# Selective scan stage: in four of sixteen states the product with the C row moves from VectorE to GpSimd

## The chip, the cores and the metric

The kernel runs on one core of a Trainium2 chip. A core has TensorE (PE) for matrix products, VectorE (DVE), ScalarE (ACT), GpSimd (POOL) and a queue that issues transfers (SP). Each engine works through its own instructions in the order in which they are written. An instruction that waits on a semaphore holds back everything behind it on its engine. The metric is the device time of one execution in microseconds (us), lower is better; times of the kernel before and of the changed kernel are medians of several runs.

## The reference, cut to what matters

The program is a decoder of two layers on 16 sequences of 128 steps with 256 channels. The change touches one of its stages, the selective scan (`_L1_attn_ref`, S6), where each channel carries 16 states:

```python
dt = jnp.einsum('bld,ed->ble', hidden_states, dt_w)
A = -jnp.exp(A_log)
delta = jax.nn.softplus(dt + dt_proj_bias)
def step(h, inp):
    delta_t, B_t, C_t, x_t = inp
    dA = jnp.exp(delta_t[..., None] * A)
    h = h * dA + (delta_t * x_t)[..., None] * B_t[:, None, :]
    y_t = jnp.einsum('bdn,bn->bd', h, C_t)
    return (h, y_t)
...
out = jax.nn.relu(y @ out_proj_weight.T + out_proj_bias)
out = out + D * hidden_states
```

For each of the 16 states n the kernel needs four things: the decay exp(delta A_n), the input u = delta x B_n, the recurrence h over time, and the product h C_n, which is summed over the states into y.

## The kernel before, in words

Channels lie on the 128 partitions, in two halves (CH = 2). The 16 sequences are taken in four quarters of four sequences (NG = 4, GB = 4), so a row of a quarter has GT = 512 columns and a tile of both halves 1024. The scan block of `stage_s6` runs 64 units, unit k being quarter k // 16 and state n = k % 16. Per unit:

- TensorE spreads the B row of state n over all partitions into `b_bank` (`spread_b`, L1333), and the C row into `c_bank` (`spread_c`, L1340); both are picked out of `parts` by a column of `eye`. Then it adds the product of the unit into `y_bank` with two matmuls against the identity (`sum_states`, L1349).
- ScalarE makes the decay, two Exp into one of two PSUM tiles `decay` (L1400), and copies the B row from `b_bank` to `b_rows` (`keep_b`, L1391).
- GpSimd multiplies u = `dx` times the B row (L1420), into a ring of four tiles `u`.
- VectorE runs the scan over 1024 columns into `h` (L1448), and multiplies `h` with the C row in `c_bank` into `hc` (L1455), both of two buffers.

Once per quarter, ScalarE copies y out of its bank (`keep_y`, L1381) in state 1 of the next quarter, TensorE projects it in two parts into `b_bank` in states 4 and 6 (`project`, L1356), ScalarE applies Relu (`relu`, L1386), and VectorE writes the result in state 9 (`finish`, L1437).

The order on each engine is written out by hand. In unit k TensorE spreads the B row of unit k + 3 (which needs the copy of the one before it out of the single `b_bank`), then projects if it is state 4 or 6 (after the copy of that B row), then spreads the C row of unit k + 1 (after the product of unit k), then sums unit k (after the same product). ScalarE makes the decay of unit k (after scan k - 2), then copies the B row of unit k + 2, then does the Relu of the state before. So ScalarE's decays stand behind copies which wait for TensorE, and TensorE's B rows stand behind sums which wait for VectorE.

## Time and profile before

| what | value |
|---|---|
| time, median of 3 runs (lowest to highest) | 1838.32 us (1837.63 to 1850.64) |
| the profiled execution: its own time, its span | 1837.21 us, 1835.4 us |
| busy in the span: PE, DVE, ACT, POOL | 1367.7, 1125.3, 714.9, 759.8 us |
| scan block, 957 to 1212 us: PE, DVE, ACT, POOL busy | 206.0, 232.2, 125.0, 151.7 of 255 us |
| L1448 scan (DVE), 64 times | 146.1 us, 2283 ns each |
| L1455 product with C (DVE), 64 times | 78.1 us, 1221 ns each |
| L1420 u (POOL), 64 times | 151.5 us, 2370 ns each |
| L1349 sums (PE), 256 passes | 135.9 us |
| L1400 decay (ACT), 128 times | 82.4 us, 680 ns each |

The stages run one behind the other with a barrier between them, so the busy shares of the whole span say little about this stage: its own stretch has to be cut out. In it VectorE is busy nine tenths of the time. A timeline row gives the start, the duration, the engine, the line and the tiles, and in brackets how long the engine had been idle before and what ended that.

### The profile page before, as it was taken

The numbers are of one execution on the slowest core, as the hardware profiler recorded it, in microseconds if no ns is written. First come the engines' busy times: TensorE is split into PE (matmuls) and PEld (weight loads), VectorE is DVE, ScalarE is ACT, GpSimd is POOL, SyncE is SP. The second block draws the span as 40 slices with busy tenths as digits, with TensorE's granted clock in tenths as the row PEclk, the third lists the DMA queues.
The fourth block names the chain that finished last, engine by engine and source line by source line (L and its number), as shares of the span: only waits on it lengthen the run. The fifth ranks groups of instructions, "written<-read, shape, count | busy, mean of one in ns | idle before, by whom it ended". The sixth has DMA issues, their size and how long they took to land. (4 is left out here: it accounts for less than half of the span.)

```text
span 1835.4 us, 21228 instructions
## 1 busy us (share of the span) xinstructions
PE 1367.7 (75%) x6760; PEld 1044.9 (57%) x6760; DVE 1125.3 (61%) x1532; ACT 714.9 (39%) x1542; POOL 759.8 (41%) x623
## 2 busy tenths in 40 slices
PE   4999999999994002400677878859249999999997
PEld 3888888888883001100522323338237888888886
DVE  5444444444446997879839999977984333333333
ACT  3344444444442323475455545424124333323221
POOL 2323333233210761348026666557933434344422
PEclk8999999999995555755879999989659999999999
DMA  6222012200000002000000000010020011010001
GB/s 188 65 47 47 9 38 46 46 0 0 0 0 0 0 0 83 1 0 0 13 0 1 0 1 1 0 47 2 0 83 11 4 44 36 12 48 1 1 1 47
DMA packets 38224, 42.31 MB, mean 23 GB/s; under 512 B 4880, under 2 KB 34496, under 8 KB 38016
## 3 DMA queue, kind: packets, MB, share of 16 engines
q1 hardware_dynamic: 38144, 41.30, 8.1%
q8 instruction: 43, 0.70, 0.2%
q14 instruction: 37, 0.30, 0.1%
HBM read 39.19 MB, written 2.10 MB: 22 GB/s over the span
## 5 line engine op out<-in xcount | busy, mean ns | idle before, releaser
L1921 POOL TENSOR_TENSOR moe_hidden_rest<-moe_hidden,moe_hidden_head 128x512 fp32r<-128x512 f32 x100 | 129.8, 1298 | 279.0 <-ACT moe_hidden_head L1862 279.0
L360 POOL TENSOR_TENSOR attn_probs<-attn_probs,attn_inverse_sums 128x512 f32<-128x512 f32 x64 | 66.7, 1042 | 351.9 <-DVE attn_inverse_sums L514 351.9
L2035 DVE TENSOR_TENSOR moe_scaled<-moe_silu,moe_value_bank 128x512 f32<-128x512 f32 x88 | 60.6, 688 | 237.4 <-PE moe_value_bank L1761 234.7
L1420 POOL TENSOR_TENSOR s_u<-s_dx,s_b_rows 128x1024 f32<-128x1024 f32 x64 | 151.5, 2370 | 89.2 <-ACT s_b_rows L1391 89.2
L1886 ACT ACTIVATE moe_silu<-moe_gate_bank 128x512 f32<-128x512 f32 x100 | 59.8, 598 | 303.1 <-PE moe_gate_bank L1761 303.1
L1448 DVE TENSOR_TENSOR_SCAN s_h<-s_decay,s_u 128x1024 f32<-128x1024 f32 x64 | 146.1, 2283 | 8.2 <-ACT s_decay L1400 8.1
L1349 PE MATMUL s_y_bank<-s_hc,all_ident 128*128 128x512 f32 x256 | 135.9, 656 | 2.5 <-ACT s_y L1381 1.4
L558 ACT ACTIVATE attn_probs<-attn_s_bank,attn_neg_max 128x128 f32<-128x128 f32 x256 | 90.6, 366 | 66.8 <-DVE attn_neg_max L507 66.8
L531 ACT ACTIVATE attn_probs_turned<-attn_t_bank 128x512 f32<-128x512 f32 x64 | 38.2, 597 | 164.5 <-PE attn_t_bank L398 164.5
L842 PE MATMUL ffn_back<-all_ident,all_y 128*128 128x128 f32 x32 | 7.2, 418 | 123.4 <-PEq L69 123.4
L500 DVE TENSOR_SCALAR attn_keys<-attn_k_bank,attn_bk 128x512 f32<-128x512 f32 x64 | 48.1, 751 | 72.6 <-PE attn_k_bank L379 72.6
L1400 ACT ACTIVATE s_decay<-s_delta,s_a 128x508 f32<-128x508 f32 x128 | 82.4, 680 | 6.6 <-DVE s_h L1448 6.6
L507 DVE TENSOR_REDUCE attn_neg_max<-attn_s_bank 128x4 f32<-128x512 f32 x64 | 44.3, 692 | 65.3 <-PE attn_s_bank L444 63.6
L1455 DVE TENSOR_TENSOR s_hc<-s_h,s_c_bank 128x1024 f32<-128x1024 f32 x64 | 78.1, 1221 | 6.4 <-DVE s_h L1448 3.5
L421 PE MATMUL attn_v_bank<-attn_weight_head,attn_xh 128*128 128x256 f32 x256 | 78.2, 306 | 5.1 <-PEq L69 5.1
L1053 PE MATMUL ffn_turn_bank<-all_identb,ffn_q 128*128 128x128 bf16 x128 | 11.2, 237 | 93.6 <-DVE ffn_q L1000 93.6
L1759 PE MATMUL moe_gate_bank<-moe_xh,moe_weight_head 128*128 128x512 f32 x200 | 79.5, 397 | 1.6 <-issue 1.6
L1759 PE MATMUL moe_y_bank<-moe_hidden_head,moe_weight_head 128*128 128x512 f32 x200 | 79.1, 395 | 1.3 <-POOL moe_hidden_rest L1921 0.8
L1760 PE MATMUL moe_gate_bank<-moe_xh,moe_weight_rest 128*128 128x512 f32 x200 | 79.4, 397 | 0.0
L1761 PE MATMUL moe_y_bank<-moe_hidden_rest,moe_weight_head 128*128 128x512 f32 x200 | 78.8, 394 | 0.0
L1760 PE MATMUL moe_y_bank<-moe_hidden_head,moe_weight_rest 128*128 128x512 f32 x200 | 78.8, 394 | 0.0
L1761 PE MATMUL moe_gate_bank<-moe_xl,moe_weight_head 128*128 128x512 f32 x200 | 78.4, 392 | 0.0
(319 smaller groups left out, 4221.7 us busy)
## 6 DMA issues: line engine op xcount, KB each, us to landing
moe_raw<-in_moe_gate SPq DMA_DIRECT2D x5, 640.0 KB, 4.1
moe_raw<-in_moe_value SPq DMA_DIRECT2D x5, 640.0 KB, 5.4
moe_raw<-in_moe_down SPq DMA_DIRECT2D x5, 640.0 KB, 7.6
all_x<-in_x SPq DMA_DIRECT2D x4, 512.0 KB, 5.5
all_y<-in_ctx SPq DMA_DIRECT2D x1, 2048.0 KB, 12.7
attn_codes<-in_L_attn_wq_codes SPq DMA_DIRECT2D x8, 256.0 KB, 2.6
attn_scales<-in_L_attn_wq_scales SPq DMA_DIRECT2D x32, 64.0 KB, 3.4
attn_codes<-in_L_attn_wk_codes SPq DMA_DIRECT2D x8, 256.0 KB, 3.8
```

The source lines that it names most:

```text
L360: nc.gpsimd.tensor_tensor(PR[:, j, :, :], PR[:, j, :, :], RS[:, j, :].unsqueeze(2).to_broadcast([P, GB, T]), ALU.mult).then_inc(probs_made, 1)
L421: nc.tensor.matmul(v_bank[:, k * PW:(k + 1) * PW], XH[:, c, b, :], WH[:, w, 4 + c, :], start=c == 0, stop=False)
L558: last = nc.scalar.activation(PR[:, j, b, :], s_bank[:, b * T:(b + 1) * T], ACT.Exp, bias=NM[:, j, b:b + 1], accum_out=SM[:, j, b:b + 1])
L1349: last = nc.tensor.matmul(y_bank[:, c, :], ident[:, :], hc[:, n % 2, c, :], start=n == 0, stop=n == STATES - 1)
L1400: last = nc.scalar.activation(decay[k % 2][:, c, :].rearrange("p (b t) -> p b t", b=GB)[:, :, 1:T], delta[:, c, GB * g:GB * g + GB, 1:T], ...
L1420: nc.gpsimd.tensor_tensor(u[:, n % RING, :, :].rearrange("p c (b t) -> p c b t", b=GB), dx[:, :, GB * g:GB * g + GB, :], b_rows[:, k % (2 ...
L1448: nc.vector.tensor_tensor_scan(h[:, n % 2, :, :].rearrange("p c t -> p (c t)"), decay[k % 2][:, :, :].rearrange("p c t -> p (c t)"), u[:, ...
L1455: nc.vector.tensor_tensor(hc[:, n % 2, :, :], h[:, n % 2, :, :], c_bank[:, :].unsqueeze(1).to_broadcast([P, CH, GT]), ALU.mult).then_inc(w ...
L1759: nc.tensor.matmul(out, a_head, b_head, start=first, stop=False)
L1760: nc.tensor.matmul(out, a_rest, b_head, start=False, stop=False)
L1761: return nc.tensor.matmul(out, a_head, b_rest, start=False, stop=last)
L1921: nc.gpsimd.tensor_tensor(HL[:, r, :], hidden[:, r, :], HH[:, r, :].bitcast(F32), ALU.subtract).then_inc(hl_made, 1)
```

## The change

The set `POOLED` names the states 2, 5, 10 and 13. In these, `h` times the C row is made by GpSimd (`weigh`) into a new tile `hc_pool`, and VectorE leaves its product out. GpSimd takes the C row from `c_rows`: TensorE spreads it through `b_bank` directly behind the B row of the same unit, three units ahead, and ScalarE copies it there directly behind that B row. `h` has four buffers in place of two. TensorE adds a pooled unit's product one unit later, behind the next unit's sum, and spreads no C row into `c_bank` for it. On GpSimd the product of unit k comes behind u of unit k + 3.

```diff
+        POOLED = (2, 5, 10, 13)
-        h, hc = (s.sb(n, [P, 2, CH, GT]) for n in ("h", "hc"))
+        h, hc = s.sb("h", [P, 4, CH, GT]), s.sb("hc", [P, 2, CH, GT])
+        hc_pool, c_rows = s.sb("hc_pool", [P, CH, GT]), s.sb("c_rows", [P, 2, GT])
...
                     nc.tensor.matmul(b_bank[:, :], eye[:, n:n + 1].to_broadcast([2 * BC, P]),
                                      parts[:, g * GT:(g + 1) * GT], start=True, stop=True).then_inc(b_made, 1)
+                    if on_pool(k):
+                        pe.wait_ge(b_kept, rows_before(k) + 1)
+                        nc.tensor.matmul(b_bank[:, :], eye[:, STATES + n:STATES + n + 1].to_broadcast([2 * BC, P]),
+                                         parts[:, g * GT:(g + 1) * GT], start=True, stop=True).then_inc(b_made, 1)
...
-                    pe.wait_ge(weighed, k + 1)
+                    product_done(pe, k)
                     for c in range(CH):
-                        last = nc.tensor.matmul(y_bank[:, c, :], ident[:, :], hc[:, n % 2, c, :],
+                        source = hc_pool[:, c, :] if on_pool(k) else hc[:, n % 2, c, :]
+                        last = nc.tensor.matmul(y_bank[:, c, :], ident[:, :], source,
...
                     if k + AHEAD < UNITS:
-                        spread_b(k + AHEAD)
+                        spread_rows(k + AHEAD)
                     if g and n in O_STEP:
-                        pe.wait_ge(b_kept, k + AHEAD + 1)
+                        pe.wait_ge(b_kept, rows_before(k + AHEAD + 1))
                         project(g - 1, O_STEP.index(n), b_bank)
-                    if k + 1 < UNITS:
+                    if k + 1 < UNITS and not on_pool(k + 1):
                         spread_c(k + 1)
-                    sum_states(k)
+                    if not on_pool(k):
+                        sum_states(k)
+                    if k and on_pool(k - 1):
+                        sum_states(k - 1)
...
                     nc.scalar.activation(b_rows[:, k % (2 * RING), :], b_bank[:, :], ACT.Copy).then_inc(b_kept, 1)
+                    if on_pool(k):
+                        act.wait_ge(b_made, rows_before(k) + 2)
+                        wait(act, pooled, on_pool_before(k) - 1)
+                        nc.scalar.activation(c_rows[:, on_pool_before(k) % 2, :], b_bank[:, :],
+                                             ACT.Copy).then_inc(b_kept, 1)
...
+                def weigh(k):
+                    pool.wait_ge(scanned, k + 1)
+                    pool.wait_ge(b_kept, rows_before(k) + 2)
+                    if on_pool_before(k):
+                        pool.wait_ge(y_made, sums_before(last_on_pool(k)) + 1)
+                    nc.gpsimd.tensor_tensor(hc_pool[:, :, :], h[:, k % 4, :, :],
+                                            c_rows[:, on_pool_before(k) % 2, :].unsqueeze(1).to_broadcast([P, CH, GT]),
+                                            ALU.mult).then_inc(pooled, 1)
+
+                for k in range(UNITS + RING - 1):
+                    if k < UNITS:
+                        product(k)
+                    if k >= RING - 1 and on_pool(k - RING + 1):
+                        weigh(k - RING + 1)
...
-                    wait(dve, weighed, k - 1)
+                    product_done(dve, k - 4)
...
-                    nc.vector.tensor_tensor(hc[:, n % 2, :, :], h[:, n % 2, :, :],
-                                            c_bank[:, :].unsqueeze(1).to_broadcast([P, CH, GT]),
-                                            ALU.mult).then_inc(weighed, 1)
+                    if not on_pool(k):
...
+                        nc.vector.tensor_tensor(hc[:, n % 2, :, :], h[:, k % 4, :, :],
+                                                c_bank[:, :].unsqueeze(1).to_broadcast([P, CH, GT]),
+                                                ALU.mult).then_inc(weighed, 1)
```

Two places on TensorE show the new order. The first is in the second quarter, from the B row that is spread in state 3 to the sum of state 4. Before (L1333 is a B row, L1340 a C row, L1349 a sum, L1356 a projection):

```order
L1333 MATMUL s_b_bank<-s_bc_parts,s_eye 128x512
L1340 MATMUL s_c_bank<-s_bc_parts,s_eye 128x512
L1349 MATMUL s_y_bank<-s_hc,all_ident 128x512 x2
L1333 MATMUL s_b_bank<-s_bc_parts,s_eye 128x512
L1356 MATMUL s_b_bank<-s_y,s_out_proj_turned 128x512 x2
L1340 MATMUL s_c_bank<-s_bc_parts,s_eye 128x512
L1349 MATMUL s_y_bank<-s_hc,all_ident 128x512 x2
```

The same stretch in the changed kernel (L1365 is a B row, L1376 a C row, L1386 a sum, L1393 a projection):

```order
L1365 MATMUL s_b_bank<-s_bc_parts,s_eye 128x512
L1376 MATMUL s_c_bank<-s_bc_parts,s_eye 128x512
L1386 MATMUL s_y_bank<-s_hc,all_ident 128x512 x2
L1386 MATMUL s_y_bank<-s_hc_pool,all_ident 128x512 x2
L1365 MATMUL s_b_bank<-s_bc_parts,s_eye 128x512
L1393 MATMUL s_b_bank<-s_y,s_out_proj_turned 128x512 x2
L1386 MATMUL s_y_bank<-s_hc,all_ident 128x512 x2
```

The sum of the pooled state 2 now stands behind the sum of state 3 and ahead of the B row of state 7 and of the projection; the C row of state 5 is gone from this place.

The second place is in the same quarter, from the second projection to the sum of state 7. Before:

```order
L1356 MATMUL s_b_bank<-s_y,s_out_proj_turned 128x512 x2
L1340 MATMUL s_c_bank<-s_bc_parts,s_eye 128x512
L1349 MATMUL s_y_bank<-s_hc,all_ident 128x512 x2
L1333 MATMUL s_b_bank<-s_bc_parts,s_eye 128x512
L1340 MATMUL s_c_bank<-s_bc_parts,s_eye 128x512
L1349 MATMUL s_y_bank<-s_hc,all_ident 128x512 x2
```

And in the changed kernel, where L1369 is the C row that goes through `b_bank`:

```order
L1393 MATMUL s_b_bank<-s_y,s_out_proj_turned 128x512 x2
L1376 MATMUL s_c_bank<-s_bc_parts,s_eye 128x512
L1386 MATMUL s_y_bank<-s_hc,all_ident 128x512 x2
L1386 MATMUL s_y_bank<-s_hc_pool,all_ident 128x512 x2
L1365 MATMUL s_b_bank<-s_bc_parts,s_eye 128x512
L1369 MATMUL s_b_bank<-s_bc_parts,s_eye 128x512
L1376 MATMUL s_c_bank<-s_bc_parts,s_eye 128x512
L1386 MATMUL s_y_bank<-s_hc,all_ident 128x512 x2
```

Between the C rows of states 7 and 8 there is now a second sum (the pooled state 5) and a second row through `b_bank` (the C row of state 10), which waits for the copy of the B row ahead of it.

## Rows read from the trace of the kernel before

**Rows 1.** Busy time in the scan block, 957 to 1212 us (engine, busy us, instructions, PEclk).

```profile
957.00:1212.00 255.00, 206.00 (x416) 75.28 (x416) 232.22 (x138) 125.01 (x205) 151.66 (x65) 0.92 0.00 0
```

**Rows 2.** VectorE's timeline, first scan, last product, last finish (start us, us, ...).

```profile
964.09 2.29 DVE L1448 TENSOR_TENSOR_SCAN s_h<-s_decay,s_u 128x1024 f32<-128x1024 f32 x1 [5.43 <-ACT s_decay L1400]
...
1202.39 1.22 DVE L1455 TENSOR_TENSOR s_hc<-s_h,s_c_bank 128x1024 f32<-128x1024 f32 x1
1211.34 1.41 DVE L1437 SCALAR_TENSOR_TENSOR all_y<-s_xt,s_skip,s_r 128x512 f32<-128x512 f32 x2 [7.73 <-ACT s_r L1386]
```

**Rows 3.** Timeline of all engines, second quarter, products and scans of states 5 to 9.

```profile
1039.55 1.22 DVE L1455 TENSOR_TENSOR s_hc<-s_h,s_c_bank 128x1024 f32<-128x1024 f32 x1 [0.43 <-DVE s_h L1448]
...
1041.03 2.29 DVE L1448 TENSOR_TENSOR_SCAN s_h<-s_decay,s_u 128x1024 f32<-128x1024 f32 x1 [0.25 <-ACT s_decay L1400]
...
1044.41 0.60 ACT L1391 ACTIVATE s_b_rows<-s_b_bank 128x512 f32<-128x512 f32 x1 [0.80 <-PE s_b_bank L1333]
...
1045.06 1.98 PE L1356 MATMUL s_b_bank<-s_y,s_out_proj_turned 128*128 128x512 f32 x4 [0.69 <-ACT s_b_rows L1391]
...
1046.97 0.50 PE L1340 MATMUL s_c_bank<-s_bc_parts,s_eye 64*128 64x512 f32 x1
1047.08 0.69 ACT L1386 ACTIVATE s_r<-s_b_bank,s_out_bias 128x512 f32<-128x512 f32 x1 [2.08 <-PE s_b_bank L1356]
...
1047.56 1.22 DVE L1455 TENSOR_TENSOR s_hc<-s_h,s_c_bank 128x1024 f32<-128x1024 f32 x1 [0.79 <-DVE s_h L1448]
1047.66 1.29 ACT L1400 ACTIVATE s_decay<-s_delta,s_a 128x508 f32<-128x508 f32 x2
...
1049.04 2.29 DVE L1448 TENSOR_TENSOR_SCAN s_h<-s_decay,s_u 128x1024 f32<-128x1024 f32 x1 [0.25 <-ACT s_decay L1400]
...
1051.36 1.22 DVE L1455 TENSOR_TENSOR s_hc<-s_h,s_c_bank 128x1024 f32<-128x1024 f32 x1
...
1052.50 2.28 DVE L1448 TENSOR_TENSOR_SCAN s_h<-s_decay,s_u 128x1024 f32<-128x1024 f32 x1
...
1052.64 0.49 PE L1340 MATMUL s_c_bank<-s_bc_parts,s_eye 64*128 64x512 f32 x1 [0.27 <-DVE s_hc L1455]
...
1053.06 1.98 PE L1349 MATMUL s_y_bank<-s_hc,all_ident 128*128 128x512 f32 x4
...
1054.97 0.49 PE L1333 MATMUL s_b_bank<-s_bc_parts,s_eye 64*128 64x512 f32 x1
1055.50 0.60 ACT L1391 ACTIVATE s_b_rows<-s_b_bank 128x512 f32<-128x512 f32 x1 [1.31 <-PE s_b_bank L1333]
1055.96 3.51 DVE L1437 SCALAR_TENSOR_TENSOR all_y<-s_xt,s_skip,s_r 128x512 f32<-128x512 f32 x2
1056.00 1.29 ACT L1400 ACTIVATE s_decay<-s_delta,s_a 128x508 f32<-128x508 f32 x2
```

**Rows 4.** TensorE's timeline behind that quarter's finish.

```profile
1062.97 0.79 PE L1340 MATMUL s_c_bank<-s_bc_parts,s_eye 64*128 64x512 f32 x1 [4.05 <-DVE s_hc L1455]
...
1063.70 3.78 PE L1349 MATMUL s_y_bank<-s_hc,all_ident 128*128 128x512 f32 x4
...
1067.41 0.75 PE L1333 MATMUL s_b_bank<-s_bc_parts,s_eye 64*128 64x512 f32 x1
```

**Rows 5.** Busy time and granted clock (PEclk) in slices behind two finishes.

```profile
1060.00:1062.00 2.00, 0.00 (x0) 0.00 (x0) 1.97 (x2) 0.30 (x1) 2.00 (x1) 0.79 0.00 0
...
1068.00:1070.00 2.00, 2.00 (x6) 0.68 (x4) 1.79 (x2) 1.78 (x3) 1.06 (x1) 1.00 0.00 0
...
1184.00:1186.00 2.00, 1.13 (x2) 0.69 (x3) 2.00 (x2) 0.89 (x2) 0.00 (x0) 0.51 0.00 0
...
1190.00:1192.00 2.00, 2.00 (x4) 0.84 (x3) 1.69 (x2) 1.78 (x3) 1.12 (x1) 0.50 0.00 0
```

**Rows 6.** Lines 1448 and 1420: duration min/median/max in ns.

```profile
L1448 DVE TENSOR_TENSOR_SCAN s_h<-s_decay,s_u x64: 2275/2282/2291, 964.1 to 1200.1; 128x1024 f32<-128x1024 f32 x64
...
L1420 POOL TENSOR_TENSOR s_u<-s_dx,s_b_rows x64: 2340/2356/2673, 960.0 to 1195.5; 128x1024 f32<-128x1024 f32 x64
```

More of the change, by code:

```diff
@@ L1312, in stage_s6 @@
         O_STEP, FINISH = (4, 6), 9
+        POOLED = (2, 5, 10, 13)
         u, b_rows = s.sb("u", [P, RING, CH, GT]), s.sb("b_rows", [P, 2 * RING, GT])
-        h, hc = (s.sb(n, [P, 2, CH, GT]) for n in ("h", "hc"))
+        h, hc = s.sb("h", [P, 4, CH, GT]), s.sb("hc", [P, 2, CH, GT])
+        hc_pool, c_rows = s.sb("hc_pool", [P, CH, GT]), s.sb("c_rows", [P, 2, GT])
+        pooled = s.sem("pooled")
         y, r = s.sb("y", [P, CH, GT]), s.sb("r", [P, CH, GT])
@@ L1321, in stage_s6, with on_pool, on_pool_before, rows_before @@
         y_bank = s.ps("y_bank", [P, CH, GT])
+        def on_pool(k):
+            return k % STATES in POOLED
+        def on_pool_before(k):
+            return k // STATES * len(POOLED) + sum(n < k % STATES for n in POOLED)
+        def rows_before(k):
+            return k + on_pool_before(k)
+        def on_vector_before(k):
+            return k - on_pool_before(k)
+        def product_done(eng, k):
+            if k >= 0 and on_pool(k):
+                eng.wait_ge(pooled, on_pool_before(k) + 1)
+            elif k >= 0:
+                eng.wait_ge(weighed, on_vector_before(k) + 1)
+        def sums_before(k):
+            return k + (1 if on_pool(k) else -1 if on_pool(k - 1) else 0)
+        def last_on_pool(k):
+            return max(i for i in range(k) if on_pool(i))
         with nc.Block() as block:
@@ L1326, in _, with spread_rows @@
             def _(pe):
-                def spread_b(k):
+                def spread_rows(k):
                     g, n = k // STATES, k % STATES
-                    wait(pe, b_kept, k)
+                    wait(pe, b_kept, rows_before(k))
                     if n > O_STEP[0] + AHEAD:
@@ L1334, in spread_b @@
                                      parts[:, g * GT:(g + 1) * GT], start=True, stop=True).then_inc(b_made, 1)
+                    if on_pool(k):
+                        pe.wait_ge(b_kept, rows_before(k) + 1)
+                        nc.tensor.matmul(b_bank[:, :], eye[:, STATES + n:STATES + n + 1].to_broadcast([2 * BC, P]),
+                                         parts[:, g * GT:(g + 1) * GT], start=True, stop=True).then_inc(b_made, 1)
                 def spread_c(k):
                     g, n = k // STATES, k % STATES
-                    wait(pe, weighed, k)
+                    wait(pe, weighed, on_vector_before(k))
                     nc.tensor.matmul(c_bank[:, :], eye[:, STATES + n:STATES + n + 1].to_broadcast([2 * BC, P]),
@@ L1360, in _ @@
                 for k in range(AHEAD):
-                    spread_b(k)
+                    spread_rows(k)
                 spread_c(0)
@@ L1388, in keep_b @@
                 def keep_b(k):
-                    act.wait_ge(b_made, k + 1)
+                    act.wait_ge(b_made, rows_before(k) + 1)
                     wait(act, u_made, k - 2 * RING + 1)
                     nc.scalar.activation(b_rows[:, k % (2 * RING), :], b_bank[:, :], ACT.Copy).then_inc(b_kept, 1)
+                    if on_pool(k):
[3 more added lines that the diff above has]
+                                             ACT.Copy).then_inc(b_kept, 1)
                 for k in range(AHEAD - 1):
@@ L1415, in _, with product @@
             def _(pool):
-                for k in range(UNITS):
+                def product(k):
                     g, n = k // STATES, k % STATES
                     wait(pool, scanned, k - RING + 1)
-                    pool.wait_ge(b_kept, k + 1)
+                    pool.wait_ge(b_kept, rows_before(k) + 1)
                     nc.gpsimd.tensor_tensor(
@@ L1446, in _ @@
                     dve.wait_ge(u_made, k + 1)
-                    wait(dve, weighed, k - 1)
+                    product_done(dve, k - 4)
                     nc.vector.tensor_tensor_scan(
-                        h[:, n % 2, :, :].rearrange("p c t -> p (c t)"),
+                        h[:, k % 4, :, :].rearrange("p c t -> p (c t)"),
                         decay[k % 2][:, :, :].rearrange("p c t -> p (c t)"),
                         u[:, n % RING, :, :].rearrange("p c t -> p (c t)"), 0.0, ALU.mult, ALU.add).then_inc(scanned, 1)
-                    dve.wait_ge(scanned, k + 1)
-                    dve.wait_ge(c_made, k + 1)
-                    wait(dve, y_made, k - 1)
-                    nc.vector.tensor_tensor(hc[:, n % 2, :, :], h[:, n % 2, :, :],
-                                            c_bank[:, :].unsqueeze(1).to_broadcast([P, CH, GT]),
-                                            ALU.mult).then_inc(weighed, 1)
+                    if not on_pool(k):
+                        dve.wait_ge(scanned, k + 1)
+                        dve.wait_ge(c_made, on_vector_before(k) + 1)
+                        if k >= 2:
+                            dve.wait_ge(y_made, sums_before(k - 2 if not on_pool(k - 2) else k - 4) + 1)
+                        nc.vector.tensor_tensor(hc[:, n % 2, :, :], h[:, k % 4, :, :],
+                                                c_bank[:, :].unsqueeze(1).to_broadcast([P, CH, GT]),
+                                                ALU.mult).then_inc(weighed, 1)
                     if g and n == FINISH:
```

## The prediction

> **What bounds the kernel now.** The stages follow each other with barriers, so I read the scan block alone: first the busy time of its stretch, then VectorE's timeline, then all engines over a few units. In the 255 us of the block VectorE is busy 232.2, TensorE 206.0, GpSimd 151.7 and ScalarE 125.0 [rows 1]. VectorE sets the pace: from the start of one product to the next scan 1.14 us (1051.36 to 1052.50), from a scan to its product 2.32 (1049.04 to 1051.36), so 3.46 a unit [rows 3]. From the first scan at 964.09 to the end of the last product at 1203.61 there are 239.5 us [rows 2]; 64 units make 221.4, three finishes of 3.51 make 10.5 [rows 3], and 7.6 us are waits. These sit mostly around the projections, where the product of state 5 is 0.43 late and the scan of state 6 0.25, then the product of state 7 0.79 and the scan of state 8 0.25, the scans on ScalarE's decay [rows 3].
>
> These waits are the clue, as they show a chain beside VectorE that is nearly as long as VectorE's own work. Its steps, start to start, are read from [rows 3]: product to the next C row on TensorE 1.28 (1051.36 to 1052.64); C row to the sum 0.42 (to 1053.06); a sum 1.91 until the next matmul (to 1054.97); B row to its copy on ScalarE 0.53 (to 1055.50); copy to the decays behind it 0.50 (to 1056.00); copy to the next TensorE row or projection 0.65 (1044.41 to 1045.06); projection to the next matmul 1.91, to the Relu 2.02 (1047.08); Relu to the decays 0.58 (1047.66); decays to the scan 1.38 (1049.04); C row to the product that reads it 0.59 (1046.97 to 1047.56). A test of the chain: from the product of state 3 by C row, sum, B row of state 7, its copy, projection, Relu and decays to the scan of state 6 it is 1.28 + 0.42 + 1.91 + 0.53 + 0.65 + 2.02 + 0.58 + 1.38 = 8.77. VectorE's own way (three products and two scans between) is 3 x 1.14 + 2 x 2.32 = 8.06. The difference, 0.71, is what the trace shows there: 0.43 + 0.25 = 0.68.
>
> **What the change takes away.** Sixteen products leave VectorE. Two scans then follow each other; I take the scan's own 2.28 [rows 3] for their distance, so each saves 3.46 - 2.28 = 1.18, together 18.9 us. At the other end, if a scan's tail overlaps the next one as a product's does (1.22 busy, 1.14 to the next), it is 1.26 and 20.2.
>
> **What it adds on idle engines.** GpSimd gets 16 products of the shape of L1420, 2.36 each [rows 6]: 38 us on top of 151.7, in a block of 255, so it stays off the pace. ScalarE gets 16 copies of 0.60 [rows 3], 9.6 us on 125. The extra buffers of `h` cost nothing and let GpSimd read while the next scans run.
>
> **What it adds on the path.** TensorE now has the pooled sum (1.91) ahead of the B row of two states later, and in four places a C row behind a B row through the one bank, which costs the round trip over ScalarE, 0.53 + 0.65 = 1.18. ScalarE's decays stand behind these rows. At the same time VectorE's side of the race gets shorter by the product that is gone. So I walk both sides again.
>
> - State 6, no projection (first quarter): product of state 3 to scan of state 6 is 1.28 + 0.42 + 1.91 + 1.91 + 0.53 + 0.50 + 1.38 = 7.93; VectorE needs 1.14 + 2.32 + 1.14 + 2.28 = 6.88. Wait 1.05. State 14 has the same pattern.
> - State 6 with the projection (three quarters): the tested chain plus one sum, 10.68 against 6.88. Wait 3.80.
> - State 8, first quarter: product of state 6, C row, two sums, B row of state 10, its copy, the pooled C row (0.42), the C row of state 8 and its product: 1.28 + 0.42 + 1.91 + 1.91 + 1.18 + 0.42 + 0.59 = 7.71 against 6.92; 0.79 late. The second copy then holds the decays of state 9: C row at 6.70, + 0.53 + 0.50 + 1.38 = 9.11, against the product's end at 8.85: 0.26 more. Together 1.05. State 0 of the next quarter, behind pooled state 13, has the same pattern.
> - State 8 with the second projection: from the scan of state 6 ScalarE's copy of B 8 comes at 0.37, decays 0.87, copy of B 9 2.16 (a pair of decays takes 1.29), the projection 2.81, C row 4.72, sums 5.14 and 7.05, B 10 8.96, pooled C row 10.14, C row 10.56, product 11.15, against 9.24 on VectorE. Late 1.91, and 0.26: about 2.15.
> - State 3 behind `keep_y`: the copy of y, 1.07 to the sum of state 0, 1.91, 0.53, 0.50, 1.38 to the scan of state 3; counted from the B copy ahead 5.89, against 5.08 for VectorE, which has no product of state 2 to fill it. 0.8 (1.07 is the copy's 1.02 and a handover; I estimate it by the 0.65 of a 0.60 copy).
> - State 14 behind the finish: TensorE idles 4.05 us there and its granted clock falls from 2.4 to 1.2 GHz: the slice 1060 to 1062 is at 0.79, and the C row then takes 0.73 and the sum 3.71 to the next matmul instead of 0.42 and 1.91 [rows 4, 5]. The changed kernel has no product of state 10 to release it and waits for that of state 11. The chain is 1.28 + 0.73 + 3.71 + 1.91 + 0.53 + 0.50 + 1.38 = 10.04, wait 3.16, if the clock is back for the pooled sum, as in the second quarter (1.00 from 1068); 4.96 if that runs slowly too, as it would in the last quarter (still 0.50 in 1190 to 1192) [rows 5]. I take 3.9, between the two.
>
> Per quarter with projections: 1.05 + 0.8 + 3.80 + 2.15 + 3.9 = 11.7, three times 35.1; the first quarter 3.15. Together 38.3 us of waits, in place of 7.6. Net: 38.3 - 7.6 - 18.9 = +11.8.
>
> One more item: at the pooled states 5 (first quarter) and 13 (all four) TensorE runs dry. After B 9 (or B 17) it waits for the product of state 6 (14): by the steps above from B 7 to the end of B 9 3.85, to that C row 6.01, so 2.16 idle. The fall behind the finish had 4.05 idle ahead of it [rows 4], about twice that; whether the clock falls at 2.16 too no row of before shows. A fall would cost 0.73 - 0.42 + 2 x (3.71 - 1.91) = 3.9 each, so five places cost between 0 and 19.5; nearer the lower end, as the idle time is half of the one seen, I count one: +15.7 in all. The profiled execution took 1837.2, its span 1835.4, so I get 1852.9; it stands 1.1 below the median of the runs, and I say 1853.
>
> VectorE and GpSimd can also meet: the finish, both inputs of which lie in SBUF, takes 3.51 beside GpSimd's work and 1.41 when GpSimd is done [rows 2, 3]; the scan, with one input in PSUM, stays between 2275 and 2291 ns [rows 6]. The Trainium skill ("SBUF — State Buffer", section "SBUF: two separate sides") calls the port pair of the two an exclusive lock, held for a whole instruction, which a VectorE instruction with two SBUF inputs contends for. By that rule the scans pass and only the finish can lose; the trace agrees for the scans, and for the finish shows 2.10 for the pair. That is a rival below.
>
> **The rivals.**
> - *The gain comes through* (0.04): the chain beside VectorE hides, waits stay at 7.6, and all 18.9 are won: 1818. TensorE's 49 idle us [rows 1] speak for it, the test of the chain against it.
> - *The clock holds* (0.12): as forecast, but TensorE keeps 2.4 GHz behind the finish; state 14 waits 1.05 and no other fall: 11.8 - 3 x 2.85 = +3.3, 1840.5. Against it: the fall is in the trace [rows 4, 5], and the idle time gets no shorter.
> - *The clock falls again* (0.35): at two or more of those five places. From the second fall the kernel is over 1% slower (11.8 + 7.8 = 19.6, 1857); four give 27, 1864. For it: TensorE idles there as it does behind the finish; against it: half as long, and a single fall is the nearer row.
> - *GpSimd blocks the finish more* (0.05): u and the pooled product of state 10 both beside it, 2.10 more in three quarters, 6.3 on top: 1859.
>
> **How the numbers follow.** The forecast has 0.44. What can be told from no change is about 1%, 18.4 us. Slower by more: the falls and the port, 0.40. Faster by more: 0.04. Within: 0.56. The low end is the clock that holds with 20.2 saved, 1839; the high end four more falls and state 14 at 4.96 in three quarters, 1872; 8 in 10 lie in 1842 to 1864.
>
> **What would show it.** VectorE: 48 products; pairs of scans 2.2 to 2.3 apart; a wait of some 3.8 on the decay ahead of the scan of state 6 in three quarters and about 1 in the first; products of states 0 and 8 late on the C row; 3 to 5 ahead of state 14. If state 6 waits under 1.5 there, the pooled sum was not in the way and the forecast is wrong. If waits on `hc_pool` are long on TensorE, GpSimd is the cause and not the order. If the block grows by over 20, the slices behind states 6 and 14 should show the clock at 0.5.

## Result and profile after

The changed kernel takes 1872.17 us, the median of four runs (1870.70 to 1874.53), against 1837.97 of the kernel before on the same chip (1835.08 to 1850.64): a ratio of 1.0179, 95% interval 1.0136 to 1.0223. It is slower, by more than twice what the forecast said: outside the 1842 to 1864 to which it gave 8 in 10, and at its high end of 1872. In some executions, of the kernel before as well, the convolution stage, which no edit touches, takes some 15 to 17 us longer (its weighing products 1489 ns each in the profile of vector_only, 1068 in that of before), so the times below leave out the executions that stand 13 us or more above the others of their kernel.

The profiled execution took 1870.7, against 1837.2 before: 33.5 more. VectorE's timeline (start us, us, engine, line, operation, tiles; in brackets the idle time ahead) shows where they lie:

```profile
965.54 2.29 DVE L1508 TENSOR_TENSOR_SCAN s_h<-s_decay,s_u 128x1024 f32<-128x1024 f32 x1 [5.43 <-ACT s_decay L1445]
...
1232.50 1.22 DVE L1517 TENSOR_TENSOR s_hc<-s_h,s_c_bank 128x1024 f32<-128x1024 f32 x1
1244.78 1.42 DVE L1497 SCALAR_TENSOR_TENSOR all_y<-s_xt,s_skip,s_r 128x512 f32<-128x512 f32 x2 [11.06 <-ACT s_r L1426]
```

Beside [rows 2]: the first scan starts 1.4 later (this start lies between 963.3 and 967.2 in the traces of this study, and the idle time ahead of it is 5.43 in both kernels, so it isn't the change's); from it to the end of the last product the block takes 268.2 in place of 239.5, 28.7 more; from there to the end of the last finish it takes 12.5 in place of 9.1, 3.4 more. That is 33.5.

The groups by line (count, then busy us and mean ns, then the idle time ahead of them and what ended it):

```profile
L1508 DVE TENSOR_TENSOR_SCAN s_h<-s_decay,s_u 128x1024 f32<-128x1024 f32 x64 | 145.9, 2284 | 43.6 <-ACT s_decay L1445 32.2 <-issue 11.4
L1517 DVE TENSOR_TENSOR s_hc<-s_h,s_c_bank 128x1024 f32<-128x1024 f32 x48 | 58.6, 1221 | 17.7 <-PE s_c_bank L1376 14.2 <-issue 1.2 <-DVE s_h L1508 0.9
...
L1476 POOL TENSOR_TENSOR s_hc_pool<-s_h,s_c_rows 128x1024 f32<-128x1024 f32 x16 | 37.5, 2345 | 0.2
```

The 16 products are gone from VectorE (48 are left), and GpSimd makes them at 2.345 each, in time: TensorE's weight loads wait 2.3 us in all for `hc_pool`. The same groups before:

```profile
L1448 DVE TENSOR_TENSOR_SCAN s_h<-s_decay,s_u 128x1024 f32<-128x1024 f32 x64 | 146.1, 2283 | 8.2 <-ACT s_decay L1400 8.1
L1455 DVE TENSOR_TENSOR s_hc<-s_h,s_c_bank 128x1024 f32<-128x1024 f32 x64 | 78.1, 1221 | 6.4 <-DVE s_h L1448 3.5
```

The idle time ahead of scans and products, less the 5.43 ahead of the first scan, is 43.6 + 17.7 - 5.4 = 55.9, and before it was 8.2 + 6.4 - 5.4 = 9.2. So 46.7 us of waits were added for some 19 us of work removed. They wait for ScalarE's decays and for TensorE's C rows, as forecast; only there is more of it. (The 11.4 put down to "issue" belong to the decays too: each of these four scans starts 0.09 behind the end of its decay.) Why there is more, the second quarter shows, beside [rows 3]. The timeline of all engines ahead of the scan of state 6:

```profile
1038.31 0.49 PE L1369 MATMUL s_b_bank<-s_bc_parts,s_eye 64*128 64x512 f32 x1 [0.69 <-ACT s_b_rows L1431]
...
1039.49 0.50 PE L1365 MATMUL s_b_bank<-s_bc_parts,s_eye 64*128 64x512 f32 x1 [0.45 <-ACT s_c_rows L1435]
...
1040.79 0.49 PE L1376 MATMUL s_c_bank<-s_bc_parts,s_eye 64*128 64x512 f32 x1 [0.80 <-DVE s_hc L1517]
...
1041.21 3.24 PE L1386 MATMUL s_y_bank<-s_hc,all_ident 128*128 128x512 f32 x4
...
1044.25 2.36 PE L1386 MATMUL s_y_bank<-s_hc_pool,all_ident 128*128 128x512 f32 x4
...
1046.54 0.50 PE L1365 MATMUL s_b_bank<-s_bc_parts,s_eye 64*128 64x512 f32 x1
1047.07 0.60 ACT L1431 ACTIVATE s_b_rows<-s_b_bank 128x512 f32<-128x512 f32 x1 [4.75 <-PE s_b_bank L1365]
...
1049.74 0.69 ACT L1426 ACTIVATE s_r<-s_b_bank,s_out_bias 128x512 f32<-128x512 f32 x1 [2.07 <-PE s_b_bank L1393]
1050.33 1.29 ACT L1445 ACTIVATE s_decay<-s_delta,s_a 128x508 f32<-128x508 f32 x2
...
1051.70 2.29 DVE L1508 TENSOR_TENSOR_SCAN s_h<-s_decay,s_u 128x1024 f32<-128x1024 f32 x1 [5.25 <-ACT s_decay L1445]
```

The chain is the forecast's, from the product of state 3: sum, pooled sum (of state 2), B row, copy, projection, Relu, decays, scan. But the two sums take 5.33 from start to the B row, where two at full clock take 3.82. The granted clock in slices (width, then busy time of PE, PEld, DVE, ACT, POOL, then PEclk), beside [rows 5]:

```profile
1040.00:1042.00 2.00, 1.21 (x3) 0.73 (x4) 2.00 (x2) 2.00 (x5) 2.00 (x2) 0.95 0.00 0
1042.00:1044.00 2.00, 2.00 (x3) 0.69 (x3) 1.97 (x2) 0.32 (x1) 2.00 (x2) 0.50 0.00 0
1044.00:1046.00 2.00, 2.00 (x4) 0.77 (x3) 2.00 (x2) 0.00 (x0) 1.39 (x1) 0.70 0.00 0
```

It fell from 2.4 to 1.2 GHz at about 1041.8 and came back at about 1045.2, and there was no idle stretch like the 4.05 of [rows 4]: only gaps of 0.69, 0.45 and 0.80 between single row matmuls. In slices of half a microsecond the clock falls 14 times between the first scan and the last product, and 3 times in the kernel before (once behind each finish but the last). Three of the 14 are these again. Four (at 990.5, 1089.5, 1161.5 and 1229.5) stand where TensorE waits 1.98 to 3.17 for the product of state 6 or 14. Five (980.5, 1011, 1041.8, 1110, 1181.5) stand as the one above, behind the rows of a pooled state and ahead of a sum; two (1055.5, 1195.5) at the second projection. The one at 1229.5 slows the tail: the last finish waits 11.06 for its Relu in place of 7.73 [rows 2].

### The profile page after: what moved, and what is told of

Read it like the earlier page. It is cut to its first block and busy times, and to the rows that moved or that the text cites. A ratio compares the mean times of both kernels' runs of the same rounds, so it can differ in the third digit from the quotient of the medians.

```text
span 1868.9 us, 21255 instructions
## 1 busy us (share of the span) xinstructions
PE 1384.8 (74%) x6759; PEld 1055.2 (56%) x6760; DVE 1105.6 (59%) x1516; ACT 723.0 (39%) x1558; POOL 795.9 (43%) x639
## 5 line engine op out<-in xcount | busy, mean ns | idle before, releaser
L1508 DVE TENSOR_TENSOR_SCAN s_h<-s_decay,s_u 128x1024 f32<-128x1024 f32 x64 | 145.9, 2284 | 43.6 <-ACT s_decay L1445 32.2
L1386 PE MATMUL s_y_bank<-s_hc,all_ident 128*128 128x512 f32 x192 | 117.2, 741 | 5.6 <-ACT s_y L1421 4.1
L1431 ACT ACTIVATE s_b_rows<-s_b_bank 128x512 f32<-128x512 f32 x64 | 37.9, 593 | 111.6 <-PE s_b_bank L1365 111.6
```

The lines of the kernel that those rows point to most:

```text
L1386: last = nc.tensor.matmul(y_bank[:, c, :], ident[:, :], source, start=n == 0, stop=n == STATES - 1)
L1508: nc.vector.tensor_tensor_scan(h[:, k % 4, :, :].rearrange("p c t -> p (c t)"), decay[k % 2][:, :, :].rearrange("p c t -> p (c t)"), u[:, ...
```

## Experiments

Block is from the start of the first scan to the end of the last product; falls are the falls of the clock within it, from slices of half a microsecond; waits are idle time ahead of scans and products, less that ahead of the first scan. These three are read from the profiled execution. The column us is the median time, and the last column that of the kernel before, run on the same chip beside it.

| kernel | block | falls | waits | us | before beside it |
|---|---|---|---|---|---|
| before | 239.5 | 3 | 9.2 | 1837.2 (profiled) | |
| changed | 268.2 | 14 | 55.9 | 1872.2 | 1837.6 |
| gpsimd_only | 239.4 | 3 | 9.2 | 1836.5 | 1836.6 |
| vector_only | 222.3 | 2 | 12.1 | 1818.7 | 1836.6 |
| late_sum | 260.4 | 13 | 43.0 | 1860.9 | 1836.6 |
| warm_after | 268.2 | 13 | 55.9 | 1870.7 | 1836.6 |
| heat_after | 253.9 | 3 | 41.4 | 1858.5 | 1836.9 |
| heat_before | 237.1 | 0 | 7.3 | 1835.7 | 1836.9 |
| full_late_sum | 251.9 | 7 | 34.9 | 1858.1 | 1837.2 |
| full_no_c_row | 243.0 | 2 | 31.3 | 1842.4 | 1837.2 |
| rows_first | 242.2 | 10 | 27.2 | 1844.8 | 1836.9 |
| rows_first_three | 234.3 | 5 | 12.8 | 1831.4 | 1836.9 |
| rows_first_before | 231.7 | 0 | 4.4 | 1829.3 | 1837.2 |
| rows_first_four | 219.4 | 1 | 15.8 | 1823.5 | 1837.2 |
| four_no_pairs | 229.3 | 7 | 19.1 | 1828.9 | 1837.4 |

**gpsimd_only: GpSimd's products alone.** To the kernel before, on GpSimd:

```diff
+                    if j >= 0 and j % STATES in POOLED:
+                        nc.gpsimd.tensor_tensor(hc_pool[:, :, :], h[:, j % 4, :, :],
+                                                c_rows[:, done % 2, :].unsqueeze(1).to_broadcast([P, CH, GT]),
```

> The kernel before, with 16 products more on GpSimd, of four of the h states with a constant row, at the places where the changed kernel has them; nothing reads them, VectorE keeps all 64 products, h has four buffers. Theory, order and clock: TensorE's and ScalarE's order is that of before, so the time is that of before, 1838, at most 5 more by the finish beside GpSimd. Rival, GpSimd: its 16 products hold VectorE up at the shared memory or come late with u, so most of the 34 us arrives: 1858 to 1872.

The block is 239.4 and the time 1836.5. The products on GpSimd cost nothing by themselves:

```profile
L1440 POOL TENSOR_TENSOR s_hc_pool<-s_h,s_c_rows 128x1024 f32<-128x1024 f32 x16 | 37.7, 2354 | 0.0
...
L1470 DVE TENSOR_TENSOR_SCAN s_h<-s_decay,s_u 128x1024 f32<-128x1024 f32 x64 | 146.1, 2283 | 8.2 <-ACT s_decay L1403 8.1
```

All 16 run, and the wait ahead of the scans is the 8.2 of before. GpSimd's work as the cause of the loss is out.

**vector_only: the removal alone.** The kernel before; TensorE sums `h` itself in the four states, nothing spreads their C row:

```diff
-                        last = nc.tensor.matmul(y_bank[:, c, :], ident[:, :], hc[:, n % 2, c, :],
+                        last = nc.tensor.matmul(y_bank[:, c, :], ident[:, :],
+                                                h[:, k % 4, c, :] if left_out(k) else hc[:, n % 2, c, :],
```

> The kernel before without the 16 products: TensorE sums h itself for those four states, in the old place and order, and no C row is spread for them (left out: the product with C in these states). Theory, order and clock: the products' 18.9 us on VectorE come through nearly whole, less some waits of about 1 us where the decays now come late: 1820 to 1828. Rival: the chain beside VectorE is already the bound wherever a product goes, order or not: 1834 to 1840.

It takes 1818.7 (five of the ten executions; over all ten the ratio is 0.9877, 0.9836 to 0.9918), 17.9 less than before and a little better than expected; the block is 17.2 less with 2.9 more waits. So a product is worth (17.2 + 2.9) / 16 = 1.26, the upper of the two values of the forecast (two scans in a row start 2.20 apart), and with TensorE's old order nearly all of it comes through. So what the change adds on TensorE and ScalarE takes the gain, not the chain as it was.

**late_sum: the pooled sum one state later.**

```diff
-                    if k and on_pool(k - 1):
-                        sum_states(k - 1)
...
+                    if k > 1 and on_pool(k - 2):
+                        sum_states(k - 2)
                     if not on_pool(k):
                         sum_states(k)
```

> The changed kernel, with the sum of a pooled state made one state later, behind that state's B row, projection and C row. Theory, order and clock: the pooled sum leaves the chain that leads to the decays, so state 6 waits 1.9 to 2.9 less (none left in the first quarter), and as TensorE has the sum to do while it would idle, some of the falls go too: the block shrinks by 12 to 20 us, the time to 1852 to 1860. Rival, GpSimd: the products stand where they stood, nothing changes, 1872. Rival, C row's round trip: its copy holds ScalarE and it stays, so most of the wait stays: 1866 to 1872.

A miss in size: 1860.9, and the block is 7.8 less where 12 to 20 was expected. The waits are 12.9 less, but the finish grew from 3.65 to 4.99, three times, and 13 falls are left. State 6 shows both parts in one trace: in the second quarter, with the clock up, it waits 1.84, the forecast's 3.80 less one sum of 1.91; in the third and fourth, under a fall, 6.09 and 6.08. In the first quarter 0.61 is left, where none was expected.

**warm_after: zeros against the falls.** Matmuls of zeros, 64 rows deep, where TensorE runs dry:

```diff
+                        nc.tensor.matmul(y_bank[:, i % CH, :], zero[:, :], parts[:, g * GT:(g + 1) * GT],
+                                         start=False, stop=False)
...
+                    keep_busy(g, FILL.get((min(g, 1), n), 0))
```

> The changed kernel, with matmuls of zeros into y_bank (they add nothing) on TensorE where it runs dry: 2 or 5 ahead of the C rows behind states 3, 6, 11 and 14, and 11 behind the finish. Theory, order and clock: the changed order makes TensorE run dry at more places, the granted clock then falls there, and the slow sums lengthen the very waits. With the zeros the falls in the scan block drop from 14 to at most 6, the block shrinks from 268 by 10 to 20 us, the time to 1852 to 1862, and state 6 waits about 3.8 again in three quarters. Rival, GpSimd: its products are what delays the block; then nothing changes, 268 and 1872. Rival, order alone: the sum and the row round trip cost what they cost at any clock; the zeros only add work, 1872 or later.

A miss: there are 13 falls (the next expectation says 14), block and waits are those of the changed kernel, and the time is 1870.7. These matmuls do not hold the clock up:

```profile
1040.00:1042.00 2.00, 1.40 (x5) 0.65 (x4) 1.97 (x3) 2.00 (x4) 2.00 (x2) 0.78 0.00 0
1042.00:1044.00 2.00, 2.00 (x3) 0.95 (x4) 2.00 (x1) 1.36 (x3) 2.00 (x1) 0.50 0.00 0
```

The clock falls within the first of these slices, with two zero matmuls in it. The run tells nothing of what the falls cost, but it serves in part as the control of the next, which fills two of the same places (state 14 of every quarter, state 3 of the later ones) and some others: extra matmuls there change nothing by being there.

**heat_after: full matmuls against the falls.**

```diff
+                        nc.tensor.matmul(y_bank[:, 0, :], minus[:, :] if i % 2 else ident[:, :],
+                                         delta[:, 0, GB * g:GB * g + GB, :].rearrange("p b t -> p (b t)"),
+                                         start=False, stop=False)
```

> The changed kernel, with pairs of full matmuls on TensorE where it runs dry: the identity times 128 x 512 of delta into y_bank, then minus the identity times the same, so that the pair adds nothing: 2 to 4 of them ahead of the C row behind states 9 and 14 in the first quarter and 3, 5, 10 and 14 in the others. The zeros of the run before had 64 rows and left 14 falls of the clock; these have the form of the sums. Theory, order and clock: with falls down to 7 or less the block shrinks from 268 to 250 to 258, the time from 1872 to 1853 to 1862. Rival, order alone: the falls get fewer and the block stays within 4 us of 268. If the falls stay at 12 to 14, nothing is told of either, and the time stays or grows by up to 5.

There are 3 falls, the block is 253.9 and the time 1858.5, as the theory had it. The same stretch as above now reads

```profile
1040.58 1.12 PE L1401 MATMUL s_y_bank<-s_delta,all_ident 128*128 128x512 f32 x2
...
1041.55 1.02 PE L1401 MATMUL s_y_bank<-s_delta,s_minus 128*128 128x512 f32 x2
...
1042.92 1.98 PE L1388 MATMUL s_y_bank<-s_hc,all_ident 128*128 128x512 f32 x4
...
1044.74 1.88 PE L1388 MATMUL s_y_bank<-s_hc_pool,all_ident 128*128 128x512 f32 x4
...
1046.55 0.49 PE L1367 MATMUL s_b_bank<-s_bc_parts,s_eye 64*128 64x512 f32 x1
```

The pair takes 1.92 and holds the C row back by 1.0, yet the sums take 3.63 in place of 5.33, and the B row comes 0.66 earlier, counted from the product of state 3 (1040.19 here, 1039.52 there). Eleven falls fewer are 14.3 us of the block less, with the pairs' own delay still in it (state 6 waits 4.58, 4.66 and 5.27): a lower bound for the falls, about half of the loss. The tail behind the block is 9.6 in place of 12.5.

**full_no_c_row: the C row's round trip.** heat_after without the pooled C rows:

```diff
-                    if on_pool(k):
-                        pe.wait_ge(b_kept, rows_before(k) + 1)
-                        nc.tensor.matmul(b_bank[:, :], eye[:, STATES + n:STATES + n + 1].to_broadcast([2 * BC, P]),
```

> heat_after, but no C row of the pooled states goes through b_bank; GpSimd multiplies with a row of ones that is set once (left out: the product with C in these four states). Theory, order and clock: the round trip of 1.18 and the copy of 0.60 behind it cost what the forecast says, so the lateness of states 8 and 0 (2.0 and 1.03 with the clock up) goes, 0.8 or less is left at state 8 where a projection stands; states 6 and 14 stay as they are (4.6 and 0.85); block 253.9 less 9 to 13. Rival: the sum alone makes the delay, the row is free: block 251 to 255.

The block is 243.0, 10.9 less than in heat_after, in the middle of what was expected. VectorE in the second quarter:

```profile
1043.99 2.29 DVE L1512 TENSOR_TENSOR_SCAN s_h<-s_decay,s_u 128x1024 f32<-128x1024 f32 x1 [3.81 <-ACT s_decay L1446]
...
1054.18 1.22 DVE L1521 TENSOR_TENSOR s_hc<-s_h,s_c_bank 128x1024 f32<-128x1024 f32 x1 [0.53 <-PE s_c_bank L1374]
1055.76 2.29 DVE L1512 TENSOR_TENSOR_SCAN s_h<-s_decay,s_u 128x1024 f32<-128x1024 f32 x1 [0.36 <-ACT s_decay L1446]
```

State 6 waits 3.81 (3.88 and 3.87 in the next quarters): the forecast's 3.80, with the clock up. Without the row state 8 is 0.53 + 0.36 late in place of heat_after's 1.70 + 0.36. Two places did not stay as expected: state 6 was to keep its 4.6, but TensorE is now early enough to be through with the pair when the product of state 3 is; and state 14 waits 3.79 and 2.50 in the last two quarters, where the two falls are.

**full_late_sum: late_sum with the clock held.** Pairs behind states 3 and 11.

> late_sum with pairs of full matmuls (behind state 11 four, behind state 3 of the later quarters two). Theory, order and clock: with the clock up, the sum's place alone is left; state 6 waits 1.89 (3.80 less one sum of 1.91) plus up to 1.0 for its own pair, in all three quarters, where late_sum had 1.84 once and 6.1 twice under falls; at most 5 falls, block 243 to 250, time 1847 to 1854. Rival: the falls of late_sum cost little; block 256 or more.

A miss in size: there are 7 falls, the block is 251.9, and the runs lie between 1853.5 and 1862.8. State 6 does wait 2.87, 2.93 and 2.94 in the three later quarters, as worked out. But four falls stayed in the first quarter and one at state 15 in each of the others, and the finish is as long as in late_sum (4.97 each); of that below.

**heat_before and rows_first_before: before with the clock held, and in another order.** The first adds two pairs behind state 9; the second has them too and issues the next B row ahead of the sums:

```diff
-                    if k + AHEAD < UNITS:
-                        spread_b(k + AHEAD)
-                    if g and n in O_STEP:
+                    projects = g and n in O_STEP
+                    if projects:
                         pe.wait_ge(b_kept, k + AHEAD + 1)
                         project(g - 1, O_STEP.index(n), b_bank)
                     if k + 1 < UNITS:
                         spread_c(k + 1)
+                    if not projects and k + AHEAD + 1 < UNITS:
+                        spread_b(k + AHEAD + 1)
                     sum_states(k)
+                    if projects:
+                        spread_b(k + AHEAD + 1)
```

> The kernel before with four of these matmuls (two pairs) behind state 9 in the three quarters that have a finish, where its three falls are. Theory, order and clock: at most one fall is left, and the block shrinks from 239.5 by 2 to 5 us, to 1832 to 1836, as the chain there has little slack to lose. Rival: the filling's own 1.9 us stand in the chain, and the gain is none or turns into a loss of 1 to 4.

No fall is left, the block is 2.4 less, and the time 1835.7 against 1836.9 (ratio 0.9991, interval 0.9982 to 1.0000): three falls cost little where the chain behind them is hardly late.

> The kernel before, VectorE with all 64 products, in the order of rows_first (next B row ahead of the sum) and with the four full matmuls behind state 9. It tells how much of the gain of rows_first_three belongs to the order and the clock and not to GpSimd's products. Theory: before has 7.0 us of waits and 3 falls; at most those go, so the block is 233 to 236 and the time 3 to 6 below before; then rows_first_three owes nearly all to that. If it gains under 2, the products on GpSimd have given the rest.

The block is 231.7 and the time 1829.3, 7.9 less: more than expected, since the waits went from 9.2 (the expectation says 7.0) to 4.4 and the finish got shorter too (2.8 in place of 3.51).

**rows_first: the changed kernel in that order,** the pooled C row through `c_bank`, copied from there by ScalarE.

> The changed kernel with TensorE's order changed: the C row of a pooled state goes through c_bank in its old place and ScalarE copies it from there (no second trip through b_bank), and the next B row is issued behind the C row and ahead of the sums. The same 16 products are on GpSimd. Theory, order and clock: the sums leave the way to the decays; state 6 waits under 2, the block shrinks from 268 to 245 to 256, the time to 1847 to 1858, still with some falls. Rival, GpSimd: with the same products on it nothing changes, 1868 to 1876. Rival, round trip alone: since ScalarE still copies 16 C rows, less than 5 us are won.

The block is 242.2 and the time 1844.8: 27.4 us of the loss are gone, though the same 16 products are on GpSimd and ScalarE still copies 16 C rows, and though 10 falls are left. The time came out better than expected, and still slower than before (ratio 1.0065 over all executions, interval 1.0039 to 1.0091). State 6 did not: it waits 4.17 to 4.23 in the three later quarters, where under 2 was expected, since the projection still stands behind two sums there, as rows further down show.

**rows_first_three, rows_first_four, four_no_pairs: towards a better kernel.** The order of rows_first, states (3, 8, 11) or (3, 6, 9, 12) on GpSimd, with pairs; the third is the second without its pairs:

```diff
-        POOLED = (2, 5, 10, 13)
+        POOLED = (3, 6, 9, 12)
+        FILL = {(1, 10): 4, (0, 13): 2, (1, 13): 2, (1, 7): 2, (0, 7): 2, (0, 10): 2}
```

Without the line of FILL this edit is also all that parts four_no_pairs from rows_first.

> The order of rows_first with three pooled states (3, 8 and 11), and full matmuls of the pair form behind state 9 of the first quarter (4) and state 12 of the others (2). Theory, order and clock: 12 products leave VectorE, 14.2 us; with the rows ahead of the sums most of that comes through, less a few waits: block 228 to 235, 1826 to 1833, faster than both kernels. Rival: a chain beside VectorE takes it all, whatever the order: 1835 or more.

> The order of rows_first with four pooled states spread evenly (3, 6, 9 and 12) and pairs of full matmuls behind states 7, 10 and 13. Theory, order and clock: 16 products give 18.9 us, waits of 8 to 12 with no fall: block 226 to 233, time 1822 to 1830. Rival: with one more product gone the chain beside VectorE takes it back, block 234 or more, no better than rows_first_three.

rows_first_three takes 1831.4, ratio 0.9976 (0.9967 to 0.9985): within what was expected, but no better than rows_first_before without any product moved, and its finish is 5.7 long three times. rows_first_four takes 1823.5, ratio 0.9905 over all executions (0.9870 to 0.9941), 0.9926 by the medians of the table, faster than both kernels and 5.8 below rows_first_before; the block of 219.4 is below the expected 226 to 233.

> rows_first_four without its pairs of full matmuls, nothing else changed. Theory, order and clock: TensorE runs dry behind states 7, 10 and 13, the clock falls 7 to 12 times in the block instead of once, each fall costs the block 1 to 2 us, and the block grows from 219.4 to 229 to 238, the time to 1833 to 1842: the gain over the kernel before goes. Rival, order alone: falls cost the block little here, as the sums are off the way to the decays; block 219 to 224, 1822 to 1828.

The block is 229.3, within the theory's bounds, but the time is 1828.9, below the 1833 to 1842 expected, and the gain over the kernel before did not go: 8.5 us by the medians of the table, though over all executions (ratio 0.9976, 0.9936 to 1.0016) it is not clear of noise. Nor is the price that of the theory. Six falls more are only 19.1 - 15.8 = 3.3 of waits, 0.6 each. The larger part of the block's 9.9 is the finish: 3.53 three times in place of 1.39, 6.4 us. (The medians differ by 5.3 only; where the rest of the 9.9 goes is open.)

Against rows_first, four_no_pairs tells what the choice of the states is worth: 15.9 us, with the same order, the same number of products on GpSimd and no pair. With state 3 on VectorE and state 2 on GpSimd the projection of state 4 stands behind two sums, which a fall makes slow as well, and the scan of state 6 is late (rows_first):

```profile
1030.85 3.44 PE L1388 MATMUL s_y_bank<-s_hc,all_ident 128*128 128x512 f32 x4
...
1034.09 2.16 PE L1388 MATMUL s_y_bank<-s_hc_pool,all_ident 128*128 128x512 f32 x4
...
1036.09 1.88 PE L1395 MATMUL s_b_bank<-s_y,s_out_proj_turned 128*128 128x512 f32 x4
...
1039.96 2.29 DVE L1518 TENSOR_TENSOR_SCAN s_h<-s_decay,s_u 128x1024 f32<-128x1024 f32 x1 [4.17 <-ACT s_decay L1453]
```

With state 3 on GpSimd both sums stand behind the projection, and the scan of state 6 does not wait (four_no_pairs):

```profile
1036.79 1.98 PE L1395 MATMUL s_b_bank<-s_y,s_out_proj_turned 128*128 128x512 f32 x4 [0.75 <-ACT s_b_rows L1437]
...
1039.13 1.98 PE L1388 MATMUL s_y_bank<-s_hc,all_ident 128*128 128x512 f32 x4
...
1040.95 1.88 PE L1388 MATMUL s_y_bank<-s_hc_pool,all_ident 128*128 128x512 f32 x4
...
1041.70 2.28 DVE L1518 TENSOR_TENSOR_SCAN s_h<-s_decay,s_u 128x1024 f32<-128x1024 f32 x1
```

As for the finish, the pairs shifted it to a moment when GpSimd waits. VectorE's finish in rows_first_four, and GpSimd around it:

```profile
1052.62 1.39 DVE L1518 SCALAR_TENSOR_TENSOR all_y<-s_xt,s_skip,s_r 128x512 f32<-128x512 f32 x2
```

```profile
1047.85 4.67 POOL L1486 TENSOR_TENSOR s_u<-s_dx,s_b_rows 128x1024 f32<-128x1024 f32 x2
1054.18 2.36 POOL L1486 TENSOR_TENSOR s_u<-s_dx,s_b_rows 128x1024 f32<-128x1024 f32 x1 [1.67 <-ACT s_b_rows L1447]
```

and in rows_first_three:

```profile
1050.69 5.72 DVE L1518 SCALAR_TENSOR_TENSOR all_y<-s_xt,s_skip,s_r 128x512 f32<-128x512 f32 x2
...
1050.76 2.35 POOL L1497 TENSOR_TENSOR s_hc_pool<-s_h,s_c_rows 128x1024 f32<-128x1024 f32 x1
1053.07 5.54 POOL L1486 TENSOR_TENSOR s_u<-s_dx,s_b_rows 128x1024 f32<-128x1024 f32 x2
```

Two instructions of 0.7 each end within 1.39 in GpSimd's gap (1052.52 to 1054.18), and take 5.72 where GpSimd works all through.

## Why the prediction was wrong

The direction of the sum and its chain were right; the clock was not. Step by step:

- **What goes** was put at 18.9, with 20.2 as the other end. vector_only gives 1.26 a product, the other end. In the changed kernel VectorE's own work fell by 18.4 only (46.7 + 0.4 - 28.7): 16 x 1.22 = 19.5, less 1.1 by which instructions had started ahead of the end of the one before them and, with a wait between, no longer do.
- **The waits by order** hold in the later quarters wherever the clock stays up. State 3 waits 0.80 three times in the changed kernel, forecast 0.8. State 6 waits 3.81 to 3.88 in full_no_c_row, forecast 3.80. State 8 is 1.70 + 0.36 late in heat_after, forecast 2.15; state 0 is 0.64 to 0.67 and 0.36 late, forecast 1.05; state 14 waits 0.85, forecast 1.05 for the clock up. In the changed kernel state 14 waits 3.04, 3.98 and 3.10 behind the finish, forecast 3.9. One wait has no term in the forecast: state 3 of the first quarter, 1.23 in the changed kernel, and 1.35 in vector_only, which has no pooled sum. The clock is still at 1.2 GHz there from before the block until 973.5; whether that is the cause was not tested.
- **The step that failed is "One more item".** It listed five places where TensorE runs dry, took 2.16 of idle time for half of the 4.05 of [rows 4], and counted one fall, 3.9 us. Four of the five fell, three of them with no more than 1.98 to 1.99 of idle time. Seven more fell at places that it didn't list: five behind the rows of a pooled state, two at a projection. So there were eleven falls on top of the three of before, and taking eleven away in heat_after gives back 14.3 us of the block and 2.9 of the tail. They are why state 6 waits 5.25, 6.39 and 5.31 in place of 3.80 (2.49 in place of 1.05 in the first quarter), and states 8 and 0 up to 3.41 and 3.36. The reasoning took one long idle stretch for the condition. The profile of before shows falls behind such a stretch alone, and so it bounded the fall by the wrong row. The sign that the forecast gave for a block over 20 us longer, a low clock behind states 6 and 14, did come true, at four of the places.
- **The sum of the miss,** 1870.7 - 1852.9 = 17.8: waits grew by 46.7 where the forecast has 38.3 + 3.9 - 7.6 = 34.6, 12.1 more; the tail, which the forecast left as it was, 3.4; the start of the block 1.4, not the change's; the finish 3 x 0.14 = 0.4; and VectorE's own work, which fell by 18.4 in place of 18.9, 0.5.
- **The price of a fall** was wrong as well, on the other side. Eleven falls are at least 14.3 us, 1.3 each. If the other terms hold they are at most what the forecast without its one fall is short of, 16.0 of waits and 3.4 of tail, 1.8 each. Six in four_no_pairs are 3.3, 0.6 each; three in heat_before 2.4, 0.8 each. So a fall seems to cost what its slow sums add to the chain that is late at that moment; 3.9 would be the whole of a slow row and two slow sums. The rival "The clock falls again" named the mechanism, the side and four of the places; its four falls at 3.9 gave 1864, and it was given a smaller chance than the forecast.
- **"GpSimd blocks the finish more"** priced 2.10 for each finish and did not come true in the changed kernel (3.65 against 3.51), but the finish does move the other kernels: it takes 5.72, 4.97, 3.53, 2.8 or 1.39 by where it meets GpSimd's products. The Trainium skill ("SBUF — State Buffer", section "SBUF: two separate sides") says that of a VectorE instruction with two inputs in SBUF and a GpSimd instruction that reads SBUF, the one that starts first has the shared ports for the whole of its run, and the other is held up; the trace agrees, 1.39 in the gap and 5.72 against work without one.

What stays open: how the loss of the changed kernel divides to the microsecond, since the pairs that take the falls away also hold rows back; the falls are at least 14.3 of 28.7 in the block. It is also open why the pairs of heat_after hold the clock up and the zeros of warm_after do not: they differ in rows, data and length, and in part in number and place.

## What to carry to other kernels

Moving work off the bound engine pays only if the queue of the engine behind it keeps its order: rows that feed the next units go ahead of sums that only have to be done sometime. Here that order gave back 27.4 us (rows_first), the choice of the states 15.9 more (four_no_pairs), and the pairs some 5 (rows_first_four). But of the 20 us taken from VectorE only 5.8 are left beyond what the same order, with pairs, gives without any product moved (rows_first_before). Before such a change, look in the trace at TensorE's stretches of short matmuls between waits, not only at its long idle times, and put the slow-clock length of its sums into the chain there. An instruction that meets another engine's work is priced by where it lands, so read its length anew after each shift.

## What was not expected of the hardware

- The clock fell behind four row matmuls with gaps of at most 0.80 us between them (1038.3 to 1041.2), while TensorE had begun a sum. The Trainium skill ("TensorE: Matmul & The Clock Gate", section "A second HAM failure mode: psum-queue depth-cycling") tells of a kernel whose short idle times between groups of matmuls made the clock swing; five of the 14 falls here agree, as no gap ahead of them was over 0.86 us.
- Matmuls of zeros with 64 rows, 0.40 each, left 13 falls of 14; pairs of 128 rows with data, 1.92 a pair, at partly other places, left 3.
- The finish, two instructions of 128 x 512, takes between 1.39 and 5.74 us by what GpSimd does beside it.
